# Three input buffers for the first attention layer, and a semaphore of its own for gamma

### Which function is being tuned?

```python
x = _layernorm(x + _L0_gnn_ref(...))   # A: masked attention, projection, inner layernorm with gamma, beta
x = _layernorm(x + _L1_gnn_ref(...))   # B: masked attention with biases
x = _layernorm(x + _L2_gnn_ref(...))   # C: graph convolution
x = _layernorm(x + _L3_gnn_ref(...))   # D: max pooling over differences
# the end of layer A's own function:
o = o @ w_proj + b_proj
ln = (o - mu) * jax.lax.rsqrt(var + LN_EPS) * ln_gamma + ln_beta
return o + ln
```

### Which lines change?

Layer A's input gets three buffers instead of two, with a semaphore for each, and the load of pair 2 is issued in the prelude, after the rows b_proj and beta. Gamma signals a semaphore of its own and is issued after the second of the five remaining weight blocks. The first inner normalisation waits for it. Later loads wait for the pair three back instead of two back.

```diff
@@ -40,6 +40,7 @@
 MASKED_A = -1e38
 MASKED_B = 1e9
 RING_BANKS = 4
+INPUTS = 3
 LEAD = 3
 WARM_UP = 8
 SEEDED = range(3, 4)
@@ -112,12 +113,12 @@
         bq, bk, bv, b_pool = columns_7[:, 0:2], columns_7[:, 2:4], columns_7[:, 4:6], columns_7[:, 6:7]
 
 
-        x_in_2 = {s: [sb(f"x_in_{s}{n}", [P, NB, D]) for n in range(2)] for s in "ABCD"}
+        x_in_n = {s: [sb(f"x_in_{s}{n}", [P, NB, D]) for n in range(INPUTS if s == "A" else 2)] for s in "ABCD"}
         resid_2 = {s: [sb(f"resid_{s}{n}", [P, NB, D]) for n in range(2)] for s in "AB"}
         resid_1 = {"C": sb("resid_C", [P, NB, D])}
 
         def x_in(s, p):
-            return x_in_2[s][p % 2]
+            return x_in_n[s][p % len(x_in_n[s])]
 
         def resid(s, p):
             return resid_2[s][p % 2] if s in resid_2 else resid_1[s]
@@ -174,9 +175,9 @@
         masks_ready = sem("masks_ready")
         setup_dve = sem("setup_dve")
         setup_pow = sem("setup_pow")
-        rows_loaded = {name: sem(f"rows_loaded_{name}") for name in ("A", "last", "attn", "conv")}
+        rows_loaded = {name: sem(f"rows_loaded_{name}") for name in ("A", "last", "gamma", "attn", "conv")}
         b_last_ready = sem("b_last_ready")
-        x_loaded = [sem(f"x_loaded{n}") for n in range(2)]
+        x_loaded = [sem(f"x_loaded{n}") for n in range(INPUTS)]
         result_stored = [sem(f"result_stored{n}") for n in range(2)]
         xT_hi_ready = sem("xT_hi_ready")
         scored = [sem(f"scored{g}") for g in range(GROUPS)]
@@ -268,7 +269,7 @@
             (column_rows[n:n + size], a[name].rearrange("(c p) -> c p", p=P))
             for n, size, name in ((0, 2, "L1_gnn_bq"), (2, 2, "L1_gnn_bk"), (4, 2, "L1_gnn_bv"), (6, 1, "L3_gnn_b"))
         ]
-        row_loads = [(b_proj, "L0_gnn_b_proj", "A"), (b_last, "L0_gnn_ln_beta", "last"), (gamma, "L0_gnn_ln_gamma", "A"),
+        row_loads = [(b_proj, "L0_gnn_b_proj", "A"), (b_last, "L0_gnn_ln_beta", "last"), (gamma, "L0_gnn_ln_gamma", "gamma"),
                      (b_attn, "L1_gnn_bo", "attn"), (b_conv, "L2_gnn_bias", "conv")]
         w_qkv = chunked("L0_gnn_w_qkv")
 
@@ -328,7 +329,7 @@
 
                 layer, p = units[u]
                 if layer == "A":
-                    pe.wait_ge(x_loaded[p % 2], 16 * (p // 2 + 1))
+                    pe.wait_ge(x_loaded[p % INPUTS], 16 * (p // INPUTS + 1))
                 else:
                     pe.wait_ge(normed["A"], p + 1)
                 to, done = take_bank("xT", u)
@@ -626,11 +627,15 @@
         @block.sync
         def _(sp):
             def load_x(p):
-                if p >= 2:
-
-                    sp.wait_ge(*filled("xT", unit_of["A", p - 2]))
-                    sp.wait_ge(resid_ready["A"], p - 1)
-                sp.dma_start(x_in("A", p)[:], x_dram[p]).then_inc(x_loaded[p % 2], 16)
+                if p >= INPUTS:
+
+                    sp.wait_ge(*filled("xT", unit_of["A", p - INPUTS]))
+                    sp.wait_ge(resid_ready["A"], p - INPUTS + 1)
+                sp.dma_start(x_in("A", p)[:], x_dram[p]).then_inc(x_loaded[p % INPUTS], 16)
+
+            def load_row(n):
+                dst, name, of = row_loads[n]
+                sp.dma_start(dst[:], row(name)).then_inc(rows_loaded[of], 16)
 
             load_x(0)
             for n, (src, dst, _, _, name, _) in enumerate(weight_blocks[:BLOCKS_A]):
@@ -640,16 +645,19 @@
             load_x(1)
             for dst, src in column_loads:
                 sp.dma_start(dst, src).then_inc(const_loaded, 16)
-            for dst, name, of in row_loads[:3]:
-                sp.dma_start(dst[:], row(name)).then_inc(rows_loaded[of], 16)
-            for src, dst, _, _, name, _ in weight_blocks[BLOCKS_A:]:
+            load_row(0)
+            load_row(1)
+            load_x(2)
+            for n, (src, dst, _, _, name, _) in enumerate(weight_blocks[BLOCKS_A:]):
                 sp.dma_start(dst, src).then_inc(weights_loaded[name], 16)
-            for dst, name, of in row_loads[3:]:
-                sp.dma_start(dst[:], row(name)).then_inc(rows_loaded[of], 16)
+                if n == 1:
+                    load_row(2)
+            load_row(3)
+            load_row(4)
 
             def step(u):
-                if is_unit(u, "A") and units[u][1] + 2 < pairs:
-                    load_x(units[u][1] + 2)
+                if is_unit(u, "A") and units[u][1] + INPUTS < pairs:
+                    load_x(units[u][1] + INPUTS)
                 if is_unit(u - STORE_LAG, "B"):
                     p = units[u - STORE_LAG][1]
                     for part in range(NB if u - STORE_LAG == last_unit else 1):
@@ -1054,7 +1062,7 @@
                 if p:
                     dve.wait_ge(z_ready["A"], p)
                 else:
-                    dve.wait_ge(rows_loaded["A"], 16 * 2)
+                    dve.wait_ge(rows_loaded["A"], 16)
                 tt(att_out[:], bank("proj", u)[:].rearrange("p (b d) -> p b d", b=NB), everywhere(b_proj[:]),
                    ALU.add).then_inc(att_out_ready, 1)
                 dve.wait_ge(resid_ready["A"], p + 1)
@@ -1065,6 +1073,8 @@
                 p = units[u][1]
                 if p:
                     dve.wait_ge(normed["A"], p)
+                else:
+                    dve.wait_ge(rows_loaded["gamma"], 16)
                 for b in range(NB):
                     last = stt(out=centred[:, b, :], in0=att_out[:, b, :], scalar=mean_var["I"][:, b, 0:1],
                                in1=gamma[:], op0=ALU.subtract, op1=ALU.mult)
@@ -1281,7 +1291,7 @@
                                     pattern=[[-1, P]], channel_multiplier=1).then_inc(ident_ready, 1)
 
             def add_b_last():
-                pool.wait_ge(rows_loaded["A"], 16 * 2)
+                pool.wait_ge(rows_loaded["A"], 16)
                 pool.wait_ge(rows_loaded["last"], 16)
                 tt(b_last[:], b_last[:], b_proj[:], ALU.add).then_inc(b_last_ready, 1)
 
@@ -1301,7 +1311,7 @@
                     pool.wait_ge(*emptied("proj", unit_of["A", p - 2]))
                 if p == 0:
                     pool.wait_ge(b_last_ready, 1)
-                residual("A", p, x_loaded[p % 2], 16 * (p // 2 + 1), b_last[:])
+                residual("A", p, x_loaded[p % INPUTS], 16 * (p // INPUTS + 1), b_last[:])
 
             def residual_b(u):
                 p = units[u][1]
```

### Where does the old version spend its time?

The page is one execution under the profiler, slowest core; times in us unless marked ns, Lnnn a source line. Parts: engine busy times, 40 slices in busy tenths (PEclk is TensorE's granted clock), DMA queues, the critical chain, the costliest instruction groups (busy, mean ns, idle before and its releaser), DMA issues.

```text
span 247.4 us, 6594 instructions; the slowest of 8 cores (241.1 to 247.4 us)
## 1 busy us (share of the span) xinstructions
PE 218.8 (88%) x2354; PEld 189.0 (76%) x2354; DVE 197.5 (80%) x510; ACT 201.8 (82%) x743; POOL 149.9 (61%) x159
## 2 busy tenths in 40 slices
PE   5895799999999999999999999999999999894730
PEld 2784488898887989898988899889988889773510
DVE  1661169998966797879899989988999969899985
ACT  3468379999899989998999899998999999762420
POOL 1007107474757375757487648764895396978673
PEclk9799599999999999999999999999999999997555
DMA  5896000110010001000100100010001000010022
GB/s 126 187 94 219 4 3 1 45 42 4 0 45 3 0 5 44 3 3 0 45 0 4 44 3 3 0 45 1 4 3 42 3 1 3 1 45 0 10 74 87
DMA packets 7726, 7.70 MB, mean 31 GB/s; under 512 B 519, under 2 KB 7694, under 8 KB 7694
## 3 DMA queue, kind: packets, MB, share of 16 engines
q1 hardware_dynamic: 7694, 7.28, 11.9%
HBM read 5.18 MB, written 2.10 MB: 29 GB/s over the span
## 4 chain that ended last, share of the span: by engine, by line
PE 27%; DVE 20%; ACT 19%; POOL 14%; issue 11%; DMA 6%; SPq 2%; POOLq 0%; DVEq 0%
ACT probs L711 11%; PE ring L355 6%; POOL probs L1326 5%; PE ring L405 5%; PE ring L430 5%; DMA b_last<-in_L_gnn_ln_beta 4%; PE scores L395 3%; ACT pT L725 3%; POOL rstd_I L1346 2%; PE ring L468 2%; PE ring L418 2%; DMA x_in_A<-in_x 2%; DVE stats_I L1020 2%; DVE pre_sum L1061 2%; DVE neg_max L988 1%
## 5 line engine op out<-in xcount | busy, mean ns | idle before, releaser
L1326 POOL TENSOR_TENSOR probs<-probs,inv_denom 128x512 f32<-128x512 f32 x64 | 65.7, 1049 | 58.5 <-DVE inv_denom L994 58.5
L711 ACT ACTIVATE probs<-scores,neg_max 128x128 f32<-128x128 f32 x256 | 93.4, 425 | 0.5 <-DVE neg_max L988 0.5
L711 ACT ACTIVATION_READ_ACCUMULATOR probs<-scores,neg_max 128x1 f32 x256 | 67.4, 263 | 0.0
L988 DVE TENSOR_REDUCE neg_max<-scores 128x4 f32<-128x512 f32 x64 | 40.9, 681 | 7.8 <-PE scores L395 7.8
L725 ACT COPY pT<-ring 128x512 f32<-128x512 f32 x64 | 37.3, 628 | 10.6 <-PE ring L405 10.3
L405 PE MATMUL ring<-ident,probs 128*128 128x128 f32 x256 | 36.5, 279 | 4.8 <-POOL probs L1326 4.4
L405 PEld LDWEIGHTS ring<-ident,probs 128*128 128x128 f32 x256 | 28.6, 142 | 10.6 <-issue 6.5
L395 PEld LDWEIGHTS scores<-kT,qT 32*128 32x128 f32 x512 | 17.6, 191 | 5.4 <-issue 5.2
L395 PE MATMUL scores<-kT,qT 32*128 32x128 f32 x512 | 21.3, 293 | 0.5 <-ACT kT L696 0.4
L418 PE MATMUL ring<-pT,v 128*32 128x128 f32 x512 | 18.7, 277 | 0.6 <-ACT pT L725 0.6
L981 DVE TENSOR_TENSOR xT_lo<-ring,xT_hi 128x512 fp32r<-128x512 f32 x16 | 10.9, 680 | 10.2 <-ACT xT_hi L677 10.2
(11 more groups left out here) (139 smaller groups left out, 622.6 us busy)
## 6 DMA issues: line engine op xcount, KB each, us to landing
x_in_A<-in_x SPq DMA_DIRECT2D x8, 256.0 KB, 2.7
out<-result SPq DMA_DIRECT2D x7, 256.0 KB, 2.1
stage_A<-in_L_gnn_w_qkv SPq DMA_DIRECT2D x3, 256.0 KB, 4.9
stage_A<-in_L_gnn_w_proj SPq DMA_DIRECT2D x1, 256.0 KB, 7.0
stage_B<-in_L_gnn_Wq SPq DMA_DIRECT2D x1, 256.0 KB, 10.8
stage_B<-in_L_gnn_Wk SPq DMA_DIRECT2D x1, 256.0 KB, 12.3
stage_B<-in_L_gnn_Wv SPq DMA_DIRECT2D x1, 256.0 KB, 13.0
stage_B<-in_L_gnn_Wo SPq DMA_DIRECT2D x1, 256.0 KB, 12.0
```

The lines of the kernel that those rows point to most:

```text
L711: last = nc.scalar.activation(probs[s][:, b, h, :], scores[g][:, slot * P:(slot + 1) * P], ACT.Exp, bias=neg_max[s][:, g, slot:slot + 1], ...
L988: nc.vector.tensor_reduce(neg_max[u % 2][:, g, :], scores[g][:].rearrange("p (n k) -> p n k", k=P), AX_X, ALU.max, negate=True).then_inc(m ...
L1326: tt(probs_, probs_, by, ALU.mult).then_inc(probs_ready[b * FC + c], 1)
```

### How long did it take before?

| what | us |
|---|---|
| time before, median of 3 runs (range) | 247.44 (247.03 to 249.12) |
| time of the profiled execution | 249.17 |
| its span, slowest core (core 6) | 247.4 |
| PE / DVE / ACT / POOL busy in the span | 218.8 / 197.5 / 201.8 / 149.9 |

### Faster or slower?

Run time went down by 1.1%.

With the change the kernel takes 244.41 us (median of 4 runs, 244.33 to 244.54). The kernel before takes 247.44 us (247.03 to 249.12). Two strongly disturbed runs are left out of the medians and ratios: one at 263.44 us of the kernel before, and one at 307.34 us of the kernel with the early load alone, further down. The ratio is 0.9892, 95% interval 0.9856 to 0.9928: about 1.1% faster. The profiled execution took 244.33 us and its slowest core 242.5 us.

What follows compares the result with a forecast made beforehand. The slowest core, 6, was taken to be held up early by layer A's third load; 2.50 us for the load, 1 for gamma and 1 for the clock gave -4.5, less 1.3 taken off: 244.2 us, range 241.8 to 247.5.

Steps and rivals of the forecast that it cites:

- Why the third load landed late: Slowest core's first 30 us: layer A's third load, issued at 22.05 us behind the first residual, lands 4.13 us later.
- The transposes' wait for the load: TensorE on core 6 idles 2.50 us until its transposes start at 26.22 us; loading in the prelude removes this.
- Gamma's wait: POOL's bias sum waits for gamma; it could start up to 3.0 us earlier, of which 1 us was counted.
- The clock: TensorE in the stretch after the gap should run at full clock instead of about half, worth some 1 us.
- The sum on core 6: Load wait, gamma's wait and clock together: -4.5 us on core 6, which ended last.
- 1.3 us taken off for the next core and for the delay of block B's weights: Another core then ends last, and 256 KB more stand ahead of block B's last part: 1.3 us for both.
- The strongest way to the other side: Extra load delays block B by 3 us, holding up ScalarE's copies: about 249.5 us; slower by over 1% given 0.09.
- A shift at the start passes to the end: The steady state is untouched, so a shift there should pass to the kernel's end; no size of its own.

### Why was the prediction right, and which of its steps missed?

The forecast was 244.2 us; 244.41 us was measured. The main cause of the gain is that the third input is loaded ahead of layer B's weights, so that TensorE no longer waits for it and keeps its clock. With that load put at the end of the prelude and all else of the change kept, the kernel took 248.73 us against 244.38 us beside it on the same chip. With the third buffer and the early load alone, and gamma as before, it took 244.85 us.

- **Why the third load landed late: it is issued only behind the first residual, which waits for gamma.** Only half of it. The wait puts the load behind the prelude's weights and rows, and that queue set the landing. In the kernel before the load was issued at 15.9 to 22.1 us and landed at 22.0 to 26.2 us. With two buffers and only gamma taken out of the way it was issued at 14.2 to 19.2 us and landed at 21.2 to 25.6 us (248.19 us in all). With no wait at all, but last in the prelude, it was issued at 13.0 to 17.4 us and landed at 22.4 to 25.5 us (248.73 us). On all these cores it landed 0.5 to 2.2 us after the last row ahead of it. Ahead of the weights it landed at 12.3 to 18.8 us.
- **The transposes' wait for the load, 2.50 us on core 6.** Right: it is gone on every core, and on core 6 they start at 21.70 instead of 26.22 us.
- **Gamma's wait, counted as 1 us because the first scaling needs the reciprocal too.** Right in kind, too small. On core 6 the scaling started at 21.91 us before and at 20.05 us after, so 1.9 us, and the reciprocal at the same time in both (19.79 and 19.77 us). The bias sum itself started 8.7 us earlier and not up to 3.0, because beta landed sooner too (11.0 against 16.9 us); the scaling had no use for that. With gamma's wait kept and the load early, the one core on which the bias sum came as late as 19.30 us ended 1.1 us later than core 6 of the change. Its effect on the whole kernel is none that could be measured: with only gamma's semaphore and place changed the kernel took 248.19 us against 247.49 us before.
- **The clock, counted as 1 us from mean clocks.** Too small. Core 6 ended 6.5 us earlier (247.4 to 240.9) though its transposes began only 4.52 us earlier. The other 2.0 us came after the gap, where the clock had been 0.53 in the stretch from 24 to 30 us. Short gaps cost nothing of this kind. Over the 48 cores of the six profiles, the eleven waits for this load of 0.38 to 1.51 us left the clock of that stretch at 1.00. From the transposes to the end these cores, like those without a wait, took 218.8 to 219.3 us. The ten waits of 1.64 to 4.21 us brought it to 0.51 to 0.72, and the rest took 220.3 to 221.7 us.
- **The sum on core 6, -4.5 us.** It was -6.5 us (2.50 for the load, 1.9 for gamma and 2.0 for the clock make 6.4 of it).
- **1.3 us taken off for the next core and for the delay of block B's weights.** Nearly right as a sum, but all of it is the next core: core 0 ends at 242.5 us, 1.6 us behind core 6. The extra 256 KB cost almost nothing: the last part of block B's weights (Wo) landed at 18.3 to 23.1 us, where it had landed at 18.1 to 24.2. Across the cores of the change, ScalarE's copy waited for the last of block B on one core only, 0.21 us. The strongest way to the other side, a 3 us delay of block B, did not come about.
- **A shift at the start passes to the end.** Right. On 14 of the 16 cores of the two profiles the span is the start of the third input's transposes plus 218.8 to 219.2 us (core 6 after: 21.70 and 240.9; core 4 before: 22.05 and 241.1; core 0 after: 23.30 and 242.5). The two others are those of before that had less than their full clock behind the gap: core 2 with 220.3 us and core 6 with 221.2 us.

That the load's wait and its price in clock would fall, and that another core would then end last, was right. The reason given for the late load was half right, and the clock term and gamma's term on the worst core were sized too small. That the total still came out within 0.2 us is luck: another omission made up for it. The profiled execution of before was longer than most, 249.17 us against a median of 247.44 us. By its own spans the gain is 6.5 us on core 6 less 1.6 us for the core that now ends last, so 4.9 us (247.4 to 242.5); less the 1.7 us by which that execution lay over its median, it is about 3.2 us, and the medians give 3.0 us (247.44 to 244.41). The forecast had -4.5 and +1.3, so -3.2 us: two terms too small by 2 us together, a next core that cost 0.3 us more than the 1.3, and 1.7 us not taken off for a long execution.

### What carries over to other kernels?

A prelude is a queue: what counts is when a transfer lands, and behind a megabyte of weights an early issue may land no earlier. Order the loads by the time of first use, and pay for a buffer where reuse alone keeps a small, soon-needed load behind large, later ones. Look at the gap that a late load makes in TensorE on all cores, since only the worst counts, and add what the clock loses behind the gap.

### What did the hardware show that I had not expected?

**The time to landing hangs on the queue.** The same 256 KB took 4.13 us to land when issued at 22.05 us (core 6 before) and 9.0 us when issued at 16.05 us (core 7, with only gamma taken out of the way). Both landed 0.6 us after the prelude's last row, at 26.2 and 25.1 us. In the changed kernel the fourth load is the one at the end of the queue: on core 6 it was issued at 15.67 us and landed at 25.6 us.

**A slow start of TensorE decides which core is now last.** The changed kernel's first projections on core 0, which ends last, and then on core 6, from their timelines:

```profile
11.31 0.63 PE L356 MATMUL ring<-xT_lo,w_hi_A 128*128 128x256 f32 x2
...
15.04 0.66 PE L339 MATMUL ring<-ident,x_in_A 128*128 128x128 f32 x4
```

```profile
11.13 0.39 PE L356 MATMUL ring<-xT_hi,w_hi_A 128*128 128x256 f32 x2
...
13.45 0.65 PE L339 MATMUL ring<-ident,x_in_A 128*128 128x128 f32 x4
```

Core 0 runs all its first projections at 0.63 us a pair, core 6 only until 10.8 us and then at 0.39 us, and core 0's next transposes come 1.6 us later, as its end does. Of these, 0.6 us were there when the projections began (7.76 against 7.17 us); the first transposes before them took 1.06 us on core 0 and 0.60 us on core 6. The rest is the pace. On core 6 the records show the lower level at that time (granted clock 0.50 from 8 to 10 us). On core 0 they show 1.00 for the same pace of 0.63 us, so there the durations tell more than the clock column. Both were idle for over 2 us just before. In both profiles of the whole change, the five cores that ended last (242.4 to 242.7 us) all ran every first projection at this slow pace, and they are those whose mean clock is given as 0.957 or 0.958, the highest: a high mean clock is no proof of a fast core. Why a core falls on one side or the other was not tried.
